# A decoder block in which more matrix products run in split fp32r parts, LayerNorm's last step moves to ScalarE, and the first turns get spare matrix passes

### What does this kernel compute?

```
x   = LN(x + linear_attention(x))        # q,k,v = x @ (basis @ coeffs.T); 64 channels
                                         # out = ((q k^T) * decay) v @ o_w.T * out_scale
a   = causal_attention(x) + x;  h = LN(a)            # one head of 256 features
c   = cross_attention(h, context) + h;  h2 = LN(c)
x   = LN(x + relu(LN(relu(h2 @ W1 + b1) + h2)))
p   = softmax(x @ router.T + rb)                     # 16 blocks, the best 4 are kept
x   = LN(x + relu(mask(x @ w1.T + b1)) @ w2.T + b2)  # hidden size 1024
```

### What does the change do?

It is in several parts. (1) The projections, decay scores, retrieval, router and the first causal block become split fp32r products. For that ScalarE writes the rounded parts and VectorE or GpSimd the rests (`xs`, `vs`, `sc`, `sl`, `qkv` on VectorE); some halves are packed beside each other, so that one pass makes two terms, which are added later. (2) LayerNorm's subtract and scale becomes one ScalarE activation per half with a scale and a bias; GpSimd makes the bias with two more small multiplies. (3) The router's mask loses two VectorE instructions and one transpose. (4) `spin` puts matrix passes of 512 columns with no use into the first three turns. (5) Weights are prepared in another order: the bias product moves out of the first sequence's start, two weight rests move from VectorE to GpSimd, and sequence 1 is loaded earlier. (6) The turn lists have a new order and larger lags (TensorE up to 6 instead of 4, GpSimd up to 9 instead of 4).

```diff
 TURN = {
     "tensor": [
-        ("qkv", 0), ("zt", 2), ("g", 1), ("mt", 4), ("cs", 2), ("sc", 0), ("h0", 4), ("cpt", 2),
-        ("s", 1), ("cpv", 2), ("ret", 0), ("v", 1), ("h1", 4), ("pt", 1), ("h2", 4), ("out1", 0),
-        ("x2t", 3), ("z3t", 2), ("pv", 1), ("h3", 4), ("ctx", 0), ("w1", 2), ("y0", 4), ("lg", 3),
-        ("x1t", 0), ("y1", 4),
+        ("ctx", 2), ("lg", 5), ("w1", 4), ("y1", 6), ("x1t", 2), ("y0", 6), ("zt", 3), ("qkv", 1), ("g", 2),
+        ("mt", 5), ("cs", 3), ("h0", 5), ("sc", 1), ("cpt", 3), ("s", 2), ("h1", 5), ("cpv", 3), ("v", 2),
+        ("ret", 1), ("h2", 5), ("pt", 2), ("x2t", 4), ("out1", 1), ("h3", 5), ("pv", 2), ("z3t", 3),
     ],
     "scalar": [
-        ("x1t", 1), ("ctx", 1), ("lg", 4), ("zt", 2), ("qkv", 0), ("mt", 4), ("g", 1), ("cs", 2),
-        ("cx", 0), ("cpt", 2), ("h0", 4), ("ret", 0), ("s", 1), ("v", 1), ("h1", 4), ("pt", 1),
-        ("h2", 4), ("z3t", 2), ("x2t", 3), ("h3", 4),
+        ("ln3", 4), ("z3t", 4), ("h3", 6), ("xs", 1), ("ln1", 2), ("ctx", 2), ("ln2", 3), ("x1t", 2), ("lg", 5),
+        ("zt", 3), ("ln4", 4), ("qkv", 1), ("mt", 5), ("g", 2), ("vs", 1), ("cx", 1), ("cs", 3), ("cpt", 3),
+        ("h0", 5), ("sc", 1), ("s", 2), ("h1", 5), ("v", 2), ("ret", 1), ("ln5", 4), ("h2", 5), ("pt", 2),
+        ("x2t", 4), ("ln6", 6),
     ],
     "vector": [
-        ("sc", 0), ("h0", 4), ("s", 1), ("cpv", 2), ("ret", 0), ("ln5", 3), ("v", 1), ("ln3", 2),
-        ("pt", 1), ("h1", 4), ("out1", 0), ("h2", 4), ("z3t", 2), ("ln6", 5), ("pv", 1), ("h3", 4),
-        ("x2t", 3), ("ln1", 0), ("w1", 2), ("x1t", 0), ("ln2", 1), ("lg", 3), ("ln4", 2), ("tk", 3),
-        ("ctx", 0), ("y1", 4), ("cs", 1), ("g", 0), ("x2sum", 2), ("cpt", 1),
+        ("lg", 5), ("ctx", 2), ("x1t", 2), ("tk", 5), ("y1", 6), ("qkv", 1), ("cs", 3), ("g", 2), ("x2sum", 4),
+        ("sc", 1), ("cpt", 3), ("s", 2), ("h0", 5), ("sl", 1), ("cpv", 3), ("ret", 1), ("h1", 5), ("v", 2),
+        ("pt", 2), ("out1", 1), ("x2t", 4), ("h2", 5), ("z3t", 3), ("h3", 5), ("pv", 2), ("w1", 3),
     ],
     "gpsimd": [
-        ("x2sum", 3), ("cpv", 2), ("cx", 0), ("ln3", 2), ("out1", 0), ("ln5", 3), ("pv", 1),
-        ("w1", 2), ("ln4", 2), ("ln2", 1), ("y1", 4),
+        ("cpv", 7), ("ln5", 8), ("ln3", 7), ("out1", 5), ("pv", 6), ("xs", 4), ("w1", 7), ("ln4", 7),
+        ("ln2", 6), ("sc", 4), ("x2sum", 7), ("y1", 9), ("cx", 4),
     ],
...
             def norm_scale(k, b, eps):
 
                 after(pool, s_mv[k], b + 1)
-                pool.tensor_tensor(ve[k][:, :], mv[k][:, :, 1], eps[:, :], ALU.add).then_inc(s_ve[k], 1)
-                after(pool, s_ve[k], b + 1)
-                pool.tensor_tensor(rstd[k][:, :], ve[k][:, :], half[:, :], ALU.pow).then_inc(s_rstd[k], 1)
+                pool.tensor_tensor(ve[k][:, :], mv[k][:, :, 1], eps[:, :], ALU.add).then_inc(s_norm[k], 1)
+                after(pool, s_norm[k], b * NORM + 1)
+                pool.tensor_tensor(rstd[k][:, :], ve[k][:, :], half[:, :], ALU.pow).then_inc(s_norm[k], 1)
+                after(pool, s_norm[k], b * NORM + 2)
+                pool.tensor_tensor(scaled[k][:, :], mv[k][:, :, 0], rstd[k][:, :], ALU.mult).then_inc(s_norm[k], 1)
+                after(pool, s_norm[k], b * NORM + 3)
+                pool.tensor_tensor(shift[k][:, :], scaled[k][:, :], minus[:, :], ALU.mult).then_inc(s_norm[k], 1)
 
             def affine(z, zg, out_t, s_g, s_b, b):
-                pool.tensor_tensor(zg[:, :, :], z[:, :, :], g_row[:, :, :], ALU.mult).then_inc(s_g, 1)
...
+
+            def xs(b, par):
+
+                after(pool, s["xh"], b + 1)
+                pool.tensor_tensor(x_lo[:, :, :], xT_sb[par][:, :, :], x_hi[:, :, :].bitcast(F32), ALU.subtract)\
+                    .then_inc(s["xl"], 1)
+
+            def sc(b, par):
+
+                after(pool, s["vh"], b + 1)
+                pool.tensor_tensor(v_both[:, :, CH:2 * CH], v_f[:, :, :], v_both[:, :, 0:CH].bitcast(F32), ALU.subtract)\
+                    .then_inc(s["vl"], 1)
 
             def cx(b, par):
 
                 after(pool, s["ctxh"], b + 1)
                 pool.tensor_tensor(ctx_lo[:, :, :], ctx_sb[par][:, :, :], ctx_hi[:, :, :].bitcast(F32), ALU.subtract)\
                     .then_inc(s["ctxl"], 1)
+                if isinstance(b, int) and b == 0:
+                    mask_tiles()
+                if isinstance(b, int) and b == 1:
...
+
+            def spin(b, passes):
+
+                if isinstance(b, int):
+                    for _ in range(passes.get(b, 0)):
+                        pe.matmul(pH[1][:, :], ident_r[:, :], wide, start=True, stop=True)
 
 
             pe.wait_ge(loaded["attn"], 16 * 5)
...
                 for c in range(KC):
                     mm = product(pD[:, cols(c, E)], [(raw["d"][:, k, cols(c)], raw["c"][:, k, :]) for k in range(KC)])
                 mm.then_inc(made["products"], 1)
+
+            def bias_row():
                 pe.wait_ge(loaded["xattn"], 80)
                 pe.wait_ge(made["be_wide"], 1)
                 product(pE[:, 0:E], [(be_wide[:, k, :], raw_1[:, k, :]) for k in range(KC)])\
                     .then_inc(made["products"], 1)
 
             def qkv(b, par):
-                ready(pe, b, ("rounded", ROUNDED["qkv_w"]))
-                pe.wait_ge(s_xT[par], loads(b, par))
+                ready(pe, b, ("ident", 6))
+                spin(b, {0: 9})
+                ready(pe, b, ("rest", REST["qkv_lo"]))
+                after(pe, s["xl"], b + 1)
                 after(pe, s["x1p"], b)
-                product(pA[:, 0:S], [(qkv_w[:, k, 0:2 * CH], xT_sb[par][:, k, :]) for k in range(KC)])
-                for c in range(TC):
-                    mm = product(pA[:, S + CH * c:S + CH * c + CH],
-                                 [(xT_sb[par][:, k, cols(c)], qkv_w[:, k, 2 * CH:3 * CH]) for k in range(KC)])
+                terms = []
+                for k in range(KC):
+                    terms += split(qkv_w[:, k, 0:QV], qkv_w[:, k, QL:QL + QV], x_hi[:, k, :], x_lo[:, k, :])
+                product(pA[:, 0:S], terms)
+
+                for c in range(TC):
+                    at = S + QV * c
+                    for k in range(KC):
+                        pe.matmul(pA[:, at:at + QV], x_hi[:, k, cols(c)], qkv_w[:, k, QV:QL], start=(k == 0),
+                                  stop=False)
+                        mm = pe.matmul(pA[:, at:at + CH], x_lo[:, k, cols(c)], qkv_w[:, k, QV:QV + CH], start=False,
+                                       stop=(k == KC - 1))
                 mm.then_inc(s["qkv_mm"], 1)
 
             def sc(b, par):
-                after(pe, s["v"], b + 1)
-                product(pA[:, 0:256], [(kT[:, P:S], qT[:, :])])
-                product(pA[:, 256:384], [(kT[:, 0:P], qT[:, 0:P])]).then_inc(s["sc_mm"], 1)
+                spin(b, {0: 9, 1: 2})
+                after(pe, s["qk"], b + 1)
+
+                product(pA[:, 0:256], [(k_hi[:, P:S], q_both[:, :]), (k_lo[:, P:S], q_both[:, :])])
+                product(pA[:, 256:384], [(k_hi[:, 0:P], q_both[:, 0:P]), (k_lo[:, 0:P], q_both[:, 0:P])])\
+                    .then_inc(s["sc_mm"], 1)
 
             def ret_(b, par):
-                after(pe, s["dsc"], b + 1)
-                pe.matmul(pA[:, 0:S], v_sb[:, 1, :], dsc[:, 0:256], start=True, stop=False)
-                pe.matmul(pA[:, 0:P], v_sb[:, 0, :], dsc[:, 256:384], start=False, stop=True)\
+                after(pe, s["vl"], b + 1)
+                after(pe, s["dscl"], b + 1)
+                pe.matmul(pA[:, 0:S], v_both[:, 1, :], dsc_hi[:, 0:256], start=True, stop=False)
+                pe.matmul(pA[:, 0:S], v_both[:, 1, :], dsc_lo[:, 0:256], start=False, stop=False)
+                pe.matmul(pA[:, 0:P], v_both[:, 0, :], dsc_hi[:, 256:384], start=False, stop=False)
+                pe.matmul(pA[:, 0:P], v_both[:, 0, :], dsc_lo[:, 256:384], start=False, stop=True)\
                     .then_inc(s["ret_mm"], 1)
 
             def out1(b, par):
+                spin(b, {0: 3, 1: 2, 2: 2})
                 ready(pe, b, ("rest", REST["o_lo2"]))
                 after(pe, s["retl"], b + 1)
 
...
             def x1t(b, par):
-                ready(pe, b, ("ident", 5))
+                spin(b, {1: 4, 2: 4})
                 after(pe, s_ln[1], b + 1)
                 after(pe, s["asum"], b)
                 turned(pB, x1[par]).then_inc(s["x1t_mm"], 1)
...
             def s_(b, par):
                 after(pe, s["Gl"], b + 1)
+                for k in range(KC):
+                    pe.matmul(pB[:, 256:512], G_hi[:, k, 0:P], x1T_both[:, :, k, 0:P], start=(k == 0), stop=False)
+                for k in range(KC):
+                    pe.matmul(pB[:, 256:384], G_lo[:, k, 0:P], x1T_hi[:, k, 0:P], start=False, stop=False)
+                pe.matmul(pB[:, 256:384], ident_r[:, :], causal_r[:, :], start=False, stop=True)
                 terms = []
                 for k in range(KC):
```

(177 more changed lines are left out.)

276 lines of the change are left out of this document (155 added, 121 removed).

### Where does the old version spend its time?

The page is one execution under the profiler, slowest core; times in us unless marked ns, Lnnn a source line. Parts: engine busy times, 40 slices in busy tenths (PEclk is TensorE's granted clock), DMA queues, the critical chain, the costliest instruction groups (busy, mean ns, idle before and its releaser), DMA issues.

```text
span 997.4 us, 22252 instructions
## 1 busy us (share of the span) xinstructions
PE 950.3 (95%) x7840; PEld 934.4 (94%) x7840; DVE 874.8 (88%) x2388; ACT 404.3 (41%) x1102; POOL 520.3 (52%) x702
## 2 busy tenths in 40 slices
PE   5588999999999999999999999999999999999897
PEld 3577999999999999999999999999999999999886
DVE  2488899999999999999999999999999999999883
ACT  2434344334344443434444343444444344443231
POOL 4056555455456555545654554565455456545540
PEclk9899999999999999999999999999999999999999
DMA  6410100111110011111001111100111110000000
GB/s 157 150 54 27 28 13 26 38 38 38 37 36 10 26 36 36 36 36 36 12 24 36 36 36 36 36 15 22 36 36 36 36 36 18 19 11 11 11 23 22
DMA packets 42050, 35.24 MB, mean 35 GB/s; under 512 B 12936, under 2 KB 41760, under 8 KB 42016
## 3 DMA queue, kind: packets, MB, share of 16 engines
q1 hardware_dynamic: 42016, 34.79, 11.3%
HBM read 26.39 MB, written 8.39 MB: 35 GB/s over the span
## 4 chain that ended last, share of the span: by engine, by line
PE 87%; DVE 7%; SPq 2%; DMA 1%; issue 1%; POOL 1%; ACT 0%; POOLq 0%; DVEq 0%; ACTq 0%
PE pH L724 17%; PE pH L742 17%; PE pV L495 9%; PE pA L495 8%; PE pB L495 7%; PE pC L495 5%; PE pD L495 4%; PE pH L727 3%; PE pE L495 2%; PE pB L614 2%; PE pB L618 2%; PE pB L578 1%; PE pD L578 1%; PE pC L578 1%; PE pE L578 1%; SPq L292 1%
## 5 line engine op out<-in xcount | busy, mean ns | idle before, releaser
L424 POOL TENSOR_TENSOR ve<-mv,eps_xattn 128x2 f32<-128x2 f32 x96 | 19.2, 200 | 287.1 <-DVE mv L979 287.1
L426 POOL TENSOR_TENSOR rstd<-ve,half 128x2 f32<-128x2 f32 x192 | 144.7, 754 | 15.0
L975 DVE BATCH_NORM_STATS2 st<-work 128x6 f32<-128x256 f32 x384 | 144.6, 418 | 6.6
L724 PE MATMUL pH<-x2T_hi,w_hi 128*128 128x256 f32 x512 | 149.0, 291 | 0.9 <-DVE work L1155 0.9
L742 PE MATMUL pH<-w_hi,hid_hi 128*128 128x256 f32 x512 | 147.0, 287 | 0.0
L742 PE MATMUL pH<-w_lo,hid_hi 128*128 128x256 f32 x512 | 144.4, 282 | 0.0
L742 PE MATMUL pH<-w_hi,hid_lo 128*128 128x256 f32 x512 | 144.3, 282 | 0.0
L724 PE MATMUL pH<-x2T_lo,w_hi 128*128 128x256 f32 x512 | 143.1, 280 | 0.0
L724 PE MATMUL pH<-x2T_hi,w_lo 128*128 128x256 f32 x512 | 142.9, 279 | 0.0
L986 DVE TENSOR_SCALAR work<-work,mv,rstd 128x256 f32<-128x256 f32 x256 | 122.3, 519 | 3.3 <-POOL rstd L426 2.3
L897 ACT ACTIVATE hid_hi<-pH 128x512 fp32r<-128x512 f32 x128 | 76.3, 596 | 109.8 <-PE pH L727 109.8
(11 more groups left out here) (212 smaller groups left out, 2970.1 us busy)
## 6 DMA issues: line engine op xcount, KB each, us to landing
x_sb<-in_x SPq DMA_DIRECT2D x32, 256.0 KB, 2.7
xT_sb<-in_xT SPq DMA_DIRECT2D x32, 256.0 KB, 2.9
out<-work SPq DMA_DIRECT2D x32, 256.0 KB, 2.2
ctx_sb<-in_ctxT SPq DMA_DIRECT2D x32, 120.0 KB, 3.0
work<-in_w1T SPq DMA_DIRECT2D x1, 1024.0 KB, 11.9
work<-in_w2T SPq DMA_DIRECT2D x1, 1024.0 KB, 14.4
work<-in_basisT SPq DMA_DIRECT2D x1, 256.0 KB, 3.9
work<-in_WqT SPq DMA_DIRECT2D x1, 256.0 KB, 5.0
```

Of the source, the lines that this page charges most:

```text
L426: pool.tensor_tensor(rstd[k][:, :], ve[k][:, :], half[:, :], ALU.pow).then_inc(s_rstd[k], 1)
L724: pe.matmul(pH[f % 2][:, cols(n, S)], lhs, rhs, start=(m == 0), stop=False)
L975: t = dve.bn_stats(st[k][:, c, :], src[:, c, :])
```

### How fast was the old version?

| what | value |
|---|---|
| time of the profiled execution | 999.11 us, span 997.4 us |
| TensorE busy | 950.3 us (95%), 7840 matrix instructions |
| VectorE, ScalarE, GpSimd busy | 874.8 us (88%), 404.3 us (41%), 520.3 us (52%) |
| LayerNorm's subtract and scale on VectorE (L986), 384 in all | 122.3 + 23.3 + 23.2 us |
| copies and masks of the router on VectorE (L1133, L1139) | 33.7 us, 26.8 us |
| TensorE's waits between 150 and 900 us | none |
| TensorE's longest waits before 150 us | 8.4 us for VectorE's L939, 7.6 us for the first weights' load |
| TensorE idle in 0 to 125 us, and after 900 us | 33.6 us, 14.1 us |
| granted clock, 25 to 50 us | 0.86 (0.93 to 1.00 elsewhere) |

### What was predicted before the run?

The prediction took TensorE to bound the kernel before and after: 998 us, less 57 us (1.8 us a turn over 32 turns), plus 2 us net for ends and spins, gives 943 us, range 924 to 964.

### Did it help?

Change in run time: -0.91%.

The changed kernel takes 988.97 us (median of 4 runs, 988.32 to 989.48) beside 997.92 us for the kernel before in the same session: a ratio of 0.9909, 95% interval 0.9897 to 0.9921. It is 9.0 us faster, where 55 us were forecast, and lies outside the range of 924 to 964 us.

What follows compares the result with a forecast made beforehand.

Steps and rivals of the forecast that it cites:

- projections: TensorE's projections in each turn: from 1.70 us to 6 x 0.12 + 8 x 0.06 = 1.20, a saving of 0.5.
- decay scores, retrieval: Two TensorE steps in each turn: at the same pass prices, each was to save some 0.2 us.
- router: TensorE's router in each turn: from 0.81 us to 8 x 0.06 = 0.48, a saving of 0.33.
- the price of a narrow pass: On TensorE: an fp32r pass of 128 columns was put at 0.06 us, and narrower ones too.
- 1.8 us a turn: Sum of the savings in TensorE's turn, 57 us over 32 turns, for a new turn of 27.2 us.
- causal scores: The first causal block on TensorE in each turn: at the same pass prices it was to save 0.2 us.
- dropped transpose of the mask: One transpose fewer on TensorE in each turn, for the router's mask: a saving of 0.1 us.
- fewer changes from fp32 to fp32r: Between TensorE's passes in each turn: fewer switches of number format were to save about 0.25 us.
- the ends: First and last turns: 8.4 us wait and some clock back, about 10 us lost; +2 us net with spins.
- The feared way to the other side: LayerNorm waits in ScalarE's list, TensorE over 2 us every turn; with longer ends about 1010 us; slower had chance 0.05.
- the spare passes: The spins in the first three turns: said to lie mostly in idle time, with no size of their own.

### Why the gain was a sixth of the forecast

**The main cause, the price of a narrow pass.** The forecast priced fp32r passes that move 128 columns or fewer at 0.06 us, and built 1.8 us a turn on that. They cost 0.11. In a kernel made of nothing but passes, a pass cost the longer of two times, one that goes with the columns of its stationary operand (its weight load) and one that goes with the columns it moves (its streaming). With 128 stationary columns it took 0.108 us for 16 moving columns, 0.110 for 128, 0.120 for 256 and 0.227 for 512; with 32 stationary columns 0.032 for 16 and 0.060 for 128. A plain fp32 product shows as two instructions and cost 0.223 us for 128 moving columns, as much as two such loads, and 0.424 for 256. So cutting a narrow fp32 product into two fp32r passes trades two loads for two loads. The router took 0.81 us before and after. When its 32 or 16 weight columns were made the stationary operand, with the same eight passes moving 128 columns each, it took 0.47 us and the kernel 978.49 us instead of 988.97 (the step that would turn the logits back was left out). The projections' six passes of 256 columns and eight narrow ones were put at 6 x 0.12 + 8 x 0.06 = 1.20 us; with 0.11 for 0.06 that sum gives 1.60, and 1.61 was measured.

The number of matrix instructions points the same way without any experiment: 244 a sequence before, 245 after. The first weight loads of the router after, in the timeline of TensorE's loads:

```profile
521.15 0.19 PEld L772 LDWEIGHTS pE<-rw_both,x2T_hi 128*128 128x128 f32 x1
521.26 0.19 PEld L774 LDWEIGHTS pE<-rw_both,x2T_lo 128*128 128x128 f32 x1
521.37 0.19 PEld L772 LDWEIGHTS pE<-rw_both,x2T_hi 128*128 128x128 f32 x1
```

A load starts every 0.11 us, whether its pass moves 32 columns or 16. The Trainium skill, TensorE: Matmul & The Clock Gate, section "LDWEIGHTS (loading the stationary operand)", gives a load as the stationary operand's columns over 1.2, in ns; for 128 columns that is 107 ns, and the measured 0.108 us agrees.

**The step that misled.** The 0.06 us came from one pair of starts in the trace before: a pass of 128 columns behind a wide one at 512.97 us, and the next at 513.03. The row behind them was not looked at, nor the loads of the same passes:

```profile
513.14 0.66 PE L618 MATMUL pB<-x1T,G 128*128 128x128 f32 x4
```

```profile
512.86 0.19 PEld L615 LDWEIGHTS pB<-causal_r,ident_r 128*128 128x128 f32 x1
512.98 0.19 PEld L616 LDWEIGHTS pB<-causal_r,ident_r 128*128 128x128 f32 x1
513.08 0.53 PEld L618 LDWEIGHTS pB<-x1T,G 128*128 128x128 f32 x4
```

The next start follows after 0.11, and the loads stand 0.12 and 0.10 us apart. Only the first narrow pass behind a wide one looks that cheap, and the first wide pass behind the narrow ones pays it back: behind the router's eight passes it took 0.20 us instead of 0.12, so that the nine together take 1.01 us, about 8 x 0.11 + 0.12. The router and the short projections of the trace before stood there as a second warning: the router's eight instructions of 16 columns took 0.81 us, 0.10 each, so that the columns could not be what they paid for.

**What a turn did win.** The turn fell by 0.47 us (29.05 to 28.58) instead of 1.8. By step, from its first start to the next step's, as the mean of 22 turns between 200 and 880 us:

| step | forecast, us a turn | measured |
|---|---|---|
| projections | -0.5 | -0.09 |
| router | -0.33 | 0.00 |
| decay scores, retrieval | some -0.2 each | -0.17, -0.16 |
| causal scores | -0.2 | +0.04 |
| dropped transpose of the mask | -0.1 | -0.11 |
| fewer changes from fp32 to fp32r; all other steps | -0.25 | +0.02 |

The last term of the forecast had no row of its own and did not show. A wide pass behind fp32 instructions does take 0.20 us instead of 0.12, and such places fell from 9 a turn to 6; but 5 wide passes a turn now stand behind narrow fp32r passes and take 0.17 to 0.20 as well. The gains are where fp32 products streamed 256 columns, at 0.21 an instruction, and where a pass is gone. The projections had such products too, but they spend it on two more passes (14 instead of 12), and the causal scores keep their 12 instructions. With scores and retrieval alone put back into fp32 the turn took 28.98 us and the kernel 997.91, beside 997.53 for the kernel before in that session: the gain of the whole change was gone. In all, 42 of the 46 us that the forecast had too much are the turns, and 4 are the ends.

**What held.** TensorE bounds both kernels: it waits for nobody between 150 and 880 us, and 0.34 us taken from its passes in a turn, by exchanging the router's operands, came back as 10.5 us in all. VectorE's turn was put at 22.6 us and is 0.823 x 28.6 = 23.5; ScalarE's at 18, it is 19.3; GpSimd's at 20, it is 20.1. The feared way to the other side, TensorE waiting for ScalarE's LayerNorm in every turn, did not occur.

**The ends.** They were put at +2 us and came to +6 (32 x 0.47 = 15.0 against 9.0 measured). TensorE's 8.4 us wait for VectorE's bias step is gone, but the first product with `w2` starts at 123.6 us instead of 120.5. The forecast took the spare passes for little more than filler of idle time. Without them the kernel took 995.76 us (median of ten runs), only 0.22% under the kernel before (0.02 to 0.41%). In the profiled run without them that first product starts at 129.6 us, and the turns behind it are as long as with them, so the loss lies in the start. The granted clock was 1.00 there up to 75 us, 0.80 in the next 25 us and 0.93 in the 25 after that, where it was 1.00 with the spare passes. That is some 25 x 0.20 / 0.5 + 25 x 0.07 / 0.5 = 13.5 us at 1.2 instead of 2.4 GHz, an estimate, and costs at most half of it, 6.8 us. In the two of ten runs whose clock was 0.995 on average over the whole execution, the kernel without spare passes took 990.9. So in the median 6.8 of the 9.0 us depend on the spare passes, through the clock, and a start without them would have eaten most of what the turns won; in those two runs only 1.9. How passes in the first 70 us act on the clock after 75 us is not shown. Which of the new links in the first turns (GpSimd's two more multiplies, ScalarE's LayerNorm, the split of the inputs) made the start longer was not separated.

**LayerNorm on ScalarE** by itself is not shown to give time. With the subtract and scale back on VectorE the kernel took 1065.78 us, with turns of 30.61 us in which TensorE waited 1.7 us for VectorE. But VectorE was busy for only 27.1 us of such a turn, so the places of the steps in its list are the likelier cause, and no other places were tried. This tells neither what the move is worth nor that it was needed.

### What carries over to other kernels?

Count matrix instructions and their stationary columns before pricing a change of number format: with 128 stationary columns a pass cost 0.11 us here however few columns it moved, so splitting paid only where fp32 products streamed 256 columns; packing pays where it makes passes disappear. Where one operand is narrow, try it as the stationary one, and count what it costs that the result then lies transposed. Read the price of a pass from a long run of its kind in the timeline, with the first start behind the run, or from the loads, never from one pair behind a wide pass.

### What did the runs show of the hardware?

- Using the same stationary operand again saved nothing. In the kernel of passes every pass brought its own weight load (660 loads for 660 passes), and 24 passes of 64 columns took 53.64 - 51.05 = 2.59 us with one stationary tile, 0.108 each, as much as with four tiles in turn (29.00 - 26.40 = 2.60).
- The Trainium skill, TensorE: Matmul & The Clock Gate, section "Back-to-back issue gap", gives about 81 ns a pass for 128 moving columns and 131 ns for 512. In the kernel of passes 128 columns cost 0.110 us and 512 cost 0.227 (5.44 us for 24) with fp32r operands, so here the measurement decides.
- Without the spare passes ten runs spread over 8.6 us, with a mean granted clock of 0.977 to 0.995 over the whole execution. With them the four runs of the changed kernel lay within 1.2 us at 0.993 to 0.996. They do not always keep the clock up: of the ten runs with scores and retrieval back in fp32, which have the same spare passes, two took 1001.5 and 1001.9 us at 0.993 and 0.992, the other eight 997.6 to 999.6 at 0.996 to 0.999.
